# Shared expert interleaved with the router, and the first two routed gathers issued back to back

### What is the reference?

```python
x = x + _L0_xattn_ref(_layernorm(x), ctx_2048, ctx_2048, ...)
x = x + _L0_ffn_ref(_layernorm(x), ...)      # the mixture of experts: 2048 tokens, H = 512, 16 experts, I = 192
...
def _L0_ffn_ref(hidden_states, router_w, e_bias, gate_up_proj, down_proj, shared_gate_w, shared_up_w, shared_down_w):
    scores = jax.nn.sigmoid(x @ router_w.T)
    _, topk_idx = jax.lax.top_k(scores + e_bias[None, :], 4)
    topk_w = jnp.take_along_axis(scores, topk_idx, axis=1)
    topk_w = topk_w / (topk_w.sum(axis=-1, keepdims=True) + 1e-20)
    ...   # routed = sum over the 4 chosen experts of weight * (silu(g) * u) @ d_w.T
    shared = jax.nn.silu(x @ shared_gate_w.T) * (x @ shared_up_w.T) @ shared_down_w.T
    return routed + shared
```

### What does the change do?

- VectorE adds all four groups to X; GpSimd adds none. The normalization to xn2 moves from VectorE to ScalarE, as an activation with a scale and a bias (rstd and nmr).
- Shared halves 0 to 3 are interleaved with the router: each of these steps holds four router transposes and four score products, and the sigmoid follows step 3.
- The routing work is placed three steps later, at steps 4 to 14; the one-hot work runs in steps 9 to 12 with up to five tiles in a step, and twelve buffers in place of six. The tokens' rows are still read out after step 13.
- GpSimd issues the gathers of the first two routed tiles together, before the shared adds of halves 12 to 15, and splits the second tile's gate and up weights after these adds.
- The buffers of the later stage's first loads move in SBUF (left out below).

```diff
...
-        FULL_HOT, HOTS, GATHER_AT = 8, 3, 13
+        ROUTE_AT = B
+        GATHER_AT = 12
+        HOT_AT = {ROUTE_AT + 5: range(0, 3), ROUTE_AT + 6: range(3, 7), ROUTE_AT + 7: range(7, 12), ROUTE_AT + 8: range(12, NT)}
 
         def hots(u):
 
-            first = HOTS * (u - FULL_HOT) + 1
-            return range(max(0, min(first, NT)), max(0, min(first + HOTS, NT)))
+            return HOT_AT.get(u, range(0))
+
+        def router_bank(t):
+            u, second = t // CPB, t % 2
+            return pB[:, (u + 1) % 2] if second else pA[:, u % 2]
...
             stage_end(pool, 1)
-            for g in range(1, B):
-                gs = slice(CPB * g, CPB * (g + 1))
-                pool.wait_ge(scaled_heads, g + 1)
-                pool.wait_ge(mixed, g)
-                pool.tensor_tensor(flat(X[:, gs, :]), flat(X[:, gs, :]), qT[:, gs].rearrange("p c k n -> p (c k n)"), ALU.add).then_inc(mixed, 1)
...
@@ -738,11 +736,12 @@
             pool.wait_ge(shared_stored, 16)
             pool.wait_ge(rowtok_ready, 1)
             gather_tile(SHARED_T)
-            add_shared(GATHER_AT)
+            gather_tile(SHARED_T + 1)
             gu_split(SHARED_T)
-            for u in range(GATHER_AT + 1, 2 * SHARED_T):
+            for u in range(GATHER_AT, 2 * SHARED_T):
                 add_shared(u)
-            for n in range(SHARED_T + 1, ETILES):
+            gu_split(SHARED_T + 1)
+            for n in range(SHARED_T + 2, ETILES):
                 gather_tile(n)
...
-            for t in range(NT):
-                if t % CPB == 0:
-                    act.wait_ge(mv_ready, B + 1 + t // CPB)
-                    std_of(slice(t, t + CPB)).then_inc(std_ready, 1)
+            def std_r(g):
+                act.wait_ge(mv_ready, B + 1 + g)
+                std_of(slice(CPB * g, CPB * (g + 1))).then_inc(std_ready, 1)
+
+            def norm_r(g):
+                act.wait_ge(scaled_r, g + 1)
+                for t in range(CPB * g, CPB * (g + 1)):
+                    act.activation(xn2[:, t, :], X[:, t, :], ACT.Identity, bias=nmr[:, t:t + 1], scale=rstd[:, t:t + 1]).then_inc(xn2_ready, 1)
+
+            def keep_xT(t):
                 act.wait_ge(xT_done, KC * B + t + 1)
                 if t >= 2:
                     act.wait_ge(sc_done, t - 1)
-                act.activation(flat(xT2[:, t % 2]), pA[:, t % 2], ACT.Copy).then_inc(xT_kept, 1)
-
...
             def step(i, k, looped, routed, stored):
-                if looped or 4 * i + k + 1 < HALVES:
+                u = 4 * i + k
+                if looped or u + 1 < HALVES:
                     x_split(i, k + 1)
                 h_split(i, k - 1)
                 if not stored:
-                    for t in hots(4 * i + k - 1):
+                    for t in hots(u - 1):
                         tokens_of(t)
+                    if u < ROUTE_AT:
+                        keep_xT(CPB * u)
+                        keep_xT(CPB * u + 1)
+                    if u + 1 < ROUTE_AT:
+                        std_r(u + 1)
                 if routed and k % 2 == 1 and (looped or 2 * i + (k + 1) // 2 < ETILES) and not kept(i, (k + 1) // 2):
                     dn_split(i, (k + 1) // 2)
                 if routed and k % 2 == 0 and (looped or 2 * i + (k + 2) // 2 < ETILES):
                     gu_split(i, (k + 2) // 2)
                 silu(i, k)
+                if not stored:
+                    if u < ROUTE_AT:
+                        keep_xT(CPB * u + 2)
+                        keep_xT(CPB * u + 3)
+                    if u + 1 < ROUTE_AT:
+                        norm_r(u + 1)
                 if k % 2 == 0:
                     y_keep(i, k - 2, stored)
                     y_keep(i, k - 1, stored)
...
-            act.wait_ge(sc_done, NT)
-            act.activation(flat(sc[:, :, :]), pC[:, 0, 0:NT * NE], ACT.Sigmoid).then_inc(sc_ready, 1)
-            for m in range(2):
-                gu_split(0, m)
-                dn_split(0, m)
+                if not stored:
+                    if u == ROUTE_AT - 1:
+                        act.wait_ge(sc_done, NT)
+                        act.activation(flat(sc[:, :, :]), pC[:, 1, 0:NT * NE], ACT.Sigmoid).then_inc(sc_ready, 1)
+
+            std_r(0)
+            norm_r(0)
+            gu_split(0, 0)
+            x_split(0, 0)
+            x_split(0, 1)
+            dn_split(0, 0)
+            keep_xT(0)
+            keep_xT(1)
+            std_r(1)
+            silu(0, 0)
+            keep_xT(2)
+            keep_xT(3)
+            norm_r(1)
+            gu_split(0, 1)
+            dn_split(0, 1)
             for s in (gw_hi, dw_hi):
                 act.wait_ge(s, done(1))
                 act.sem_inc(s, SHARED_T - 2)
-            x_split(0, 0)
-            x_split(0, 1)
-            silu(0, 0)
             for i, k, looped in flat_steps():
...
-            def norm_r(g):
+            def mix(g):
+                gs = slice(CPB * g, CPB * (g + 1))
+                dve.wait_ge(scaled_heads, g + 1)
+                dve.tensor_tensor(flat(X[:, gs, :]), flat(X[:, gs, :]), qT[:, gs].rearrange("p c k n -> p (c k n)"), ALU.add).then_inc(mixed, 1)
+
+            def scale_r(g):
                 gs = slice(CPB * g, CPB * (g + 1))
                 dve.wait_ge(mv_ready, B + 1 + g)
                 dve.wait_ge(std_ready, B + 1 + g)
                 steps(dve.reciprocal(rstd[:, gs], std[:, gs]))
-                for t in range(CPB * g, CPB * (g + 1)):
-                    normed(xn2[:, t, :], t).then_inc(xn2_ready, 1)
-
-            gained(0)
-            dve.wait_ge(scaled_heads, 1)
-            dve.tensor_tensor(flat(X[:, 0:CPB, :]), flat(X[:, 0:CPB, :]), qT[:, 0:CPB].rearrange("p c k n -> p (c k n)"), ALU.add).then_inc(mixed, 1)
-            stats_r(0)
-            gained(1)
-            gained(2)
-            norm_r(0)
-            gained(3)
-            for g in range(1, B):
-                stats_r(g)
-                norm_r(g)
+                dve.scalar_tensor_tensor(out=nmr[:, gs], in0=mv[:, gs, 0], scalar=-1.0, in1=rstd[:, gs], op0=ALU.mult, op1=ALU.mult).then_inc(scaled_r, 1)
...
 
+            gained(0)
+            mix(0)
+            stats_r(0)
+            gained(1)
+            scale_r(0)
+            mix(1)
             x_split(0, 0)
             x_split(0, 1)
+            stats_r(1)
             gate(0, 0)
+            scale_r(1)
+            gained(2)
...
 
             def ahead(u):
-                if u == 1:
+                r = u - ROUTE_AT
+                if u + 1 < B:
+                    mix(u + 1)
+                    stats_r(u + 1)
+                if r == 0:
                     biased()
-                if u <= TOPK:
-                    best(u - 1)
-                if u == TOPK + 2:
+                if r in range(TOPK):
+                    best(r)
+                if r == 5:
+                    tile_table()
+                if r > 5:
+                    for t in hots(u)[:2]:
+                        hot(t)
+
+            def behind(u):
+                r = u - ROUTE_AT
+                if u + 1 < B:
+                    scale_r(u + 1)
+                if u + 2 < B:
+                    gained(u + 2)
+                if r in range(TOPK):
+                    take(r)
+                if r == TOPK - 1:
+                    chosen()
+                if r == TOPK:
+                    places()
                     bases()
-                if u == FULL_HOT - 1:
-                    tile_table()
-                if u >= FULL_HOT:
-                    for t in hots(u)[:1]:
-                        hot(t)
-
-            def behind(u):
-                if u <= TOPK:
-                    take(u - 1)
-                if u == TOPK:
-                    chosen()
-                if u == TOPK + 1:
-                    places()
-                if u == TOPK + 2:
                     slots()
                     halves_of_slots()
-                for t in hots(u)[u >= FULL_HOT:]:
+                for t in hots(u)[2 * (r > 5):]:
                     hot(t)
-                if u == GATHER_AT:
+                if r == 9:
                     rows_of_tokens()
-                if u == GATHER_AT + 1:
+                if r == 10:
                     shares()
...
                     dn_split(i, (k + 1) // 2)
+                if unrolled:
+                    behind(4 * i + k)
...
                 for k in range(KC):
-                    ins = pe.matmul(pC[:, 0, t * NE:(t + 1) * NE], xT2[:, t % 2, k], rw[:, k, :], start=k == 0, stop=k == KC - 1)
+                    ins = pe.matmul(pC[:, 1, t * NE:(t + 1) * NE], xT2[:, t % 2, k], rw[:, k, :], start=k == 0, stop=k == KC - 1)
                 ins.then_inc(sc_done, 1)
 
-            pe.wait_ge(rout_loaded, 32)
-            for t in range(NT):
+            def router_turn(t):
                 pe.wait_ge(xn2_ready, t + 1)
+                pe.wait_ge(x_lo_e, done(t // CPB))
                 if t >= 2:
                     pe.wait_ge(xT_kept, KC * B + t - 1)
```

(90 more changed lines are left out.)

### Where does the old version spend its time?

The page is one execution under the profiler, slowest core; times in us unless marked ns, Lnnn a source line. Parts: engine busy times, 40 slices in busy tenths (PEclk is TensorE's granted clock), DMA queues, the critical chain, the costliest instruction groups (busy, mean ns, idle before and its releaser), DMA issues. The chain is left out here.

```text
span 1427.1 us, 21678 instructions
## 1 busy us (share of the span) xinstructions
PE 1234.8 (87%) x7384; PEld 1028.4 (72%) x7384; DVE 794.2 (56%) x1238; ACT 666.2 (47%) x1089; POOL 820.6 (58%) x470
## 2 busy tenths in 40 slices
PE   5356727888899999999982899999999999999999
PEld 2246627766688888888772688787878787878887
DVE  5369897396344444444446548653774578552223
ACT  1456621435566676766652443534343343632331
POOL 0179924324576666766644179636874578635562
PEclk9769875699999999999996999999999999999999
DMA  7188620320699999999996144216531354123321
GB/s 248 47 243 248 188 76 1 118 73 17 200 295 293 292 289 286 299 291 278 264 310 191 59 133 160 76 47 205 171 116 53 129 187 157 59 74 118 99 93 45
DMA packets 100867, 232.92 MB, mean 163 GB/s; under 512 B 14400, under 2 KB 30784, under 8 KB 100800
## 3 DMA queue, kind: packets, MB, share of 16 engines
q1 hardware_dynamic: 88160, 190.59, 41.7%
q0 software_dynamic: 12640, 41.43, 10.1%
HBM read 198.42 MB, written 33.55 MB: 163 GB/s over the span
## 5 line engine op out<-in xcount | busy, mean ns | idle before, releaser
L709 POOL TENSOR_TENSOR gu_lo<-gu_raw,gu_hi 128x1536 fp32r<-128x1536 f32 x49 | 171.1, 3493 | 135.3 <-ACT gu_hi L906 135.3
L762 POOL TENSOR_TENSOR wgu_lo<-wgu_raw,wgu_hi 128x2048 fp32r<-128x2048 f32 x31 | 143.8, 4638 | 143.0 <-ACT wgu_hi L994 142.9
L1603 PE MATMUL pB<-gu_hi,x_hi 128*128 128x384 f32 x440 | 161.0, 366 | 4.2 <-DVE x_lo L1341 4.2
L1605 PE MATMUL pB<-gu_hi,x_lo 128*128 128x384 f32 x440 | 151.0, 343 | 0.0
L1341 DVE TENSOR_TENSOR x_lo<-pA,x_hi 128x512 fp32r<-128x512 f32 x110 | 75.8, 690 | 135.2 <-ACT x_hi L918 135.1
L1604 PE MATMUL pB<-gu_lo,x_hi 128*128 128x384 f32 x440 | 150.9, 343 | 0.0
L1512 DVE TENSOR_TENSOR fsg<-fsg,pB 128x512 f32<-128x512 f32 x64 | 42.6, 682 | 173.6 <-ACT fsg L1048 173.6
L1433 DVE SCALAR_TENSOR_TENSOR X<-G,ck,X 128x512 f32<-128x512 f32 x56 | 114.2, 2040 | 37.2 <-DMA G<-Ys,slot 35.7
L772 POOL TENSOR_TENSOR fh_lo<-fsg,fh_hi 128x512 fp32r<-128x512 f32 x64 | 84.6, 1344 | 74.9 <-ACT fh_hi L1053 74.6
L1603 PE MATMUL pA<-r_hi,wgu_hi 128*128 128x512 f32 x256 | 101.2, 395 | 8.1 <-DVE fsg L1512 5.1
L1048 ACT ACTIVATE fsg<-pA 128x512 f32<-128x512 f32 x64 | 38.0, 597 | 148.6 <-PE pB L1605 148.1
(11 more groups left out here) (345 smaller groups left out, 3310.4 us busy)
## 6 DMA issues: line engine op xcount, KB each, us to landing
gu_raw<-gate_upT SPq DMA_DIRECT2D x49, 768.0 KB, 4.9
Ys<-yo SPq DMA_DIRECT2D x94, 256.0 KB, 4.5
Mb<-M_dram SPq DMA_DIRECT2D x8, 2048.0 KB, 12.0
wgu_raw<-w_gateT SPq DMA_DIRECT2D x32, 512.0 KB, 3.6
wgu_raw<-w_upT SPq DMA_DIRECT2D x32, 512.0 KB, 4.5
wdn_raw<-w_downT SPq DMA_DIRECT2D x32, 512.0 KB, 3.7
dn_raw<-downT SPq DMA_DIRECT2D x98, 128.0 KB, 4.9
dn_raw<-downT SPq DMA_DIRECT2D x49, 192.0 KB, 4.9
```

Of the source, the lines that this page charges most:

```text
L709: pool.tensor_tensor(gu_lo[:, p], gu_raw[:, p], gu_hi[:, p].bitcast(F32), ALU.subtract).then_inc(gw_lo, 1)
L762: pool.tensor_tensor(wgu_lo[:, p], wgu_raw[:, p], wgu_hi[:, p].bitcast(F32), ALU.subtract).then_inc(wgu_lo_made, 1)
L1603: pe.matmul(out_, ah, bh, start=c == 0, stop=False)
L1605: ins = pe.matmul(out_, al, bh, start=False, stop=c == n - 1)
```

### How fast was the old version?

| what | before |
| --- | --- |
| median of 3 runs | 1430.86 us (1428.67 to 1434.84) |
| the profiled execution's own time, and its span | 1428.84 us, 1427.1 us |
| TensorE busy | 1234.8 us, 87% of the span |
| VectorE, ScalarE, GpSimd busy | 56%, 47%, 58% |

### What was expected?

Three serial stretches were taken to bound the kernel: the TensorE-bound router, shared steps filled by VectorE's routing, and two gather waits. The sum 3 + 6 + 5 = 14 us, less about 2, gave 12 us: 1419 us, range 1404 to 1430.

### Did it help?

Change in run time: -1.4%.

The changed kernel took 1411.58 us (median of 4 runs, 1410.13 to 1418.89) beside 1432.85 us for the kernel before: a ratio of 0.9862, 95% interval 0.9828 to 0.9896, or about 19.8 us less. This ratio, like those of the experiments, is the one on record; it is not the quotient of the two medians, which differ by 21.3 us. The profiled execution took 1411.60 us, its span 1409.8 us.

What follows compares the result with a forecast made beforehand.

Steps and rivals of the forecast that it cites:

- the routing's start: First routing operation on VectorE, behind the router: expected about 1 us later, near 278 instead of 277.04.
- the gathers: Behind the row numbers: 6 us from issuing the first gather at once, 5 us from issuing both together.
- what the interleaved steps cost: Shared steps interleaved with the router: an estimated 13 us a step, chained through residual add, statistics, table swaps, normalization and splits.
- The stretch from the routing's first operation to the row numbers: VectorE's routing work, 63.7 us before: about 4 us shorter, sharing VectorE with ten shared steps instead of thirteen.
- lumpier routing steps: Deduction from the forecast sum for routing steps on VectorE becoming less even: about 2 us off 14 us.
- The first gather: GpSimd, behind the row numbers: issued at once instead of 6.4 us later, worth 6 us in the sum.
- Both gathers together: First two routed tiles: 6 us from the first gather, about 5 of 9.38 us idling before the second tile's split.
- The forecast's own remainder: Second routed tile: the weight split behind the last shared adds was expected to remain as a wait; no size given.
- The strongest way to the other side: Router: TensorE stays at half clock, interleaved steps take some 20 us, routing starts 20 us later, kernel ends near 1438 us.
- What the stretches save: Behind the three serial stretches TensorE sets the pace, so their savings were expected to come through whole.

### Why was the prediction right in its direction and short in its size?

The forecast was 1419 us, 12 us less than before; the change took 19.8 us off. Of the terms of its sum two were far off, in opposite directions: the routing's start by 9.8 us, the gathers by 8.3 us. That the total came so near is in part luck.

**The routing's start was forecast 1 us later; it came 8.8 us earlier** (66.3 us after the first scaled heads instead of 75.1). This is the step that failed. It took the router of the kernel before as bound by TensorE (20.07 of 20.50 us, but read from 233.5 us on), and so the start as a matter of what the interleaved steps cost. Their cost was forecast well: 13 us a step, and the splits of halves 2, 3 and 4 at 233.06, 247.61 and 261.00 us give 14.0. What was missed is that the old router started late. In the kernel before VectorE's first four normalizations took 10.07 us while GpSimd added the next groups to X for 11.06 us, and TensorE waited for them (its second tile's transposes began at 223.18 after 3.46 us of idling). With nothing changed but GpSimd's adds, moved to VectorE, the same four took 1.91 us, the routing began at 66.9 us, and the kernel took 0.9952 of the time before (0.9934 to 0.9970): 6.9 us. The interleaving itself moved the start by under 1 us (from 67.0 us, with adds and gathers changed alone, to 66.3 us).

Two of the four can be read singly in the trace of the kernel before: the first took 4.51 us and the second 4.72 us, each ending 0.3 us behind one of GpSimd's adds (218.48 behind 218.19, 223.12 behind 222.84). The Trainium skill, page "SBUF — State Buffer", section "Who interferes with whom", says that a VectorE tensor_scalar in its two-port mode contends with GpSimd for a shared port pair, that a VectorE operation with two SBUF inputs contends with a GpSimd instruction that reads SBUF, and that whoever issues first keeps the pair for its whole instruction while the other waits. The trace agrees: 4.51 and 4.72 us against 1.91 us for all four once the adds were gone; the rows don't show which mode the operations ran in. The waits of 6.42 and 6.18 us told below go beyond that rule, for they lasted over several GpSimd instructions.

**The stretch from the routing's first operation to the row numbers was forecast 4 us shorter; it was 6.9 us shorter** (63.7 to 56.7). The mechanism was right: VectorE stays nearly full there (58.97 of 65 us), and with three shared steps done beside the router, ten remain beside the routing instead of thirteen. That accounts for the 4 us forecast, at 1.5 us a step; the 2 us that the forecast took off for lumpier routing steps did not show. With adds and gathers changed and no interleaving the stretch was still 63.3 us, so 6.6 us come from the interleaving together with the normalization on ScalarE, the routing's new places and the twelve buffers; the share of each was not measured apart.

**The first gather was forecast to go out at once, for 6 us.** It did go out 1.1 us behind the row numbers instead of 6.4, but the 6 us did not arrive: the first routed half (half 16) was split 13.1 us behind the row numbers, where it had been 11.9.

**Both gathers together were forecast to give 11 us; 2.7 us arrived** (46.5 to 43.7 us from the row numbers to half 22's split). The mechanism was right as far as the gathers go: TensorE's two waits for gathered rows, 5.80 and 6.69 us, shrank to one of 0.46 us. But they became other waits, of 6.42 us for VectorE and 2.42 us for GpSimd. The gathers go out in one block, GpSimd's weight split and two shared adds follow without a gap, and VectorE runs into that block with operations on SBUF tiles: an addition of 128 x 16 took 6.42 us, and half 16, whose high part was ready at 331.85, was split at 338.90. With the addition left out a product of 128 x 64 took 6.18 us in its place, and nothing was gained (0.9871 against 0.9862). With all six small operations placed before the block the addition took 0.17 us, and half 22 came at 38.4 us; 2.14 us of TensorE's wait for VectorE were left, now behind the split of the down weights. In the times that gain can't be seen (0.9852 against 0.9862, intervals of about half a per cent). The forecast's own remainder, the second tile's weight split behind the last shared adds (at 350.85 us), cost the other 2.42 us of waiting.

**The strongest way to the other side**, interleaved steps of 20 us at half the clock, did not come. The granted clock from 203 to 270 us was 0.75, where the kernel with adds and gathers changed but no interleaving had 0.51 in the same stretch, its router's transposes and products in one block; the interleaved steps took 14 us.

**What the stretches save was forecast to come through whole.** It did: from half 22 to the end both kernels took the same, 1039.9 and 1040.3 us. In the profiled executions without the slow addition and with the six operations moved it was 1044.8 and 1046.5 us; why was not found, so gains of a few us cannot be read from single executions.

So the outcome has two main causes, and the forecast knew one. About 7 of the 20 us come from taking GpSimd's residual adds out from beside VectorE's normalization (6.9 us, measured alone). The other is the interleaving, together with the changes that came with it (the normalization on ScalarE, the routing's new places, the twelve buffers): 7 us by the trace and 11 us by the ratios (0.9938 to 0.9862). Three shared steps fewer in the stretch that VectorE fills would be 4 to 5 us of that by the forecast's 1.5 us a step. The gathers' order brought the rest, 2 us by the ratios (0.9952 to 0.9938, not resolved) and 4 us by the trace. The normalization on ScalarE without the moved adds was not run; it too might have ended VectorE's wait.

### What carries over to other kernels?

Look for rows whose like takes a fraction of the time elsewhere, before taking an engine as bound: four operations at 10.07 us where the next four took under 3 were a wait written as busy time, with no idle time shown before it. When GpSimd gets a block of work without gaps, look at what VectorE has to do in it: here operations whose inputs all lie in SBUF waited for the block's end, while a split that reads PSUM passed a weight split unhindered. Then look at what the wait that you removed was hiding: TensorE's waits for the gathers became waits for VectorE and GpSimd. A step that is moved out of a full stretch was taken to be worth that engine's share of it: 4 to 5 us for the three steps here, of 6.6 us measured; the rest is not explained.

### What did the runs show of the hardware that was not expected?

- A waiting VectorE operation was not let in between GpSimd instructions that followed each other closely: 6.42 and 6.18 us last to the end of the weight split (3.44) and both adds (2.47) together. Both had begun 0.5 and 0.2 us ahead of the split, while GpSimd issued its last gather; yet with the six operations moved the addition took 0.17 us beside the issue of an earlier gather. In the kernel before, a normalization did come between two of GpSimd's adds (4.51 us, then 4.72 us), where 0.15 us passed from one add to the next (218.19 to 218.34); what decides is open.
- An operation with one input in PSUM was not held: in the kernel before a split of 128 x 512 took 0.69 us (at 352.61) in the middle of a weight split of GpSimd (350.78 to 354.24).
- The wait goes both ways: GpSimd's first residual add took 6.41 us beside VectorE's scaling of the heads, where its like beside the statistics took 4.53 us.
